# Local attention in the last stage: zero-padded values as the stationary operand, probabilities turned with a diagonal of reciprocal sums

## The edit

- The values are kept twice as wide: for each pair of heads two blocks of 128 columns, one with the first head in columns 0 to 63 and zeros beside it, one with the second head in columns 64 to 127. They become the stationary operand and the turned probabilities the moving one, so a pair's two heads add up into one 128x128 block of d_psO that already stands transposed. The transposes of the output go; ScalarE copies d_psO straight to d_oT.
- The row sums are no longer divided out behind the product. For every group VectorE takes two reciprocals per row, GpSimd multiplies the identity by them (d_diag), and a matmul of the probabilities with that diagonal turns and scales them at once. It stands where the transpose stood, one slot later.
- The products with the values come one slot later as well; probabilities have three buffers in place of two.

```diff
--- before.py
+++ after.py
@@ -1556,6 +1556,9 @@
 D_LG, D_LB, D_BA, D_BG, D_NCOL = 0, 1, 2, 2 + NFD, 2 + 2 * NFD
 
 
+PR_RING = 3
+
+
 def schedule_d():
 
 
@@ -1575,14 +1578,14 @@
         for g in range(8):
             place(at + g, ("score", q, g))
             place(at + g + 1, ("exp", q, g))
-            place(at + g + 2, ("turn_p", q, g))
-            place(at + g + 3, ("pv", q, g))
+            place(at + g + 1, ("norm_p", q, g))
+            place(at + g + 3, ("turn_p", q, g))
+            place(at + g + 4, ("pv", q, g))
     for q in range(UNITS):
         at = 8 * q
         for t in range(TPS):
             last = at + 4 * t + 3
-            place(last + 3, ("norm_o", q, t))
-            place(last + 4, ("turn_o", q, t))
+            place(last + 4, ("take_o", q, t))
             place(last + 5, ("out_o", q, t))
         place(at + 15, ("shift", q), ("rstd_f", q))
         place(at + 16, ("norm_f", q))
@@ -1598,10 +1601,10 @@
                 place(at + 1 + 3 * t + part, ("project", q, t, part))
             for part in range(2):
                 place(at + 3 + 3 * t + 2 * part, ("turn_qk", q, t, part))
-    rank = ('score', 'exp', 'turn_p', 'pv')
+    rank = ('score', 'exp', 'norm_p', 'pv', 'turn_p')
     order = []
     for n in sorted(slots):
-        order += sorted(slots[n], key=lambda i: rank.index(i[0]) if i[0] in rank else len(rank))
+        order += sorted(slots[n], key=lambda i: 9 if i[0] == 'pv' and i[2] % 4 == 0 else rank.index(i[0]) if i[0] in rank else len(rank))
     return order
 
 
...
-        val = [sb(f"val{u}", [P, TPS, INNER_D]) for u in range(2)]
+        val = [sb(f"val{u}", [P, TPS, CD, 2, P]) for u in range(2)]
+        diag = [sb(f"diag{u}", [P, 2, P]) for u in range(PR_RING)]
...
-        prob = [[sb(f"prob{t}{u}", [P, 2, (t + 1) * P]) for u in range(2)] for t in range(TPS)]
+        prob = [[sb(f"prob{t}{u}", [P, 2, (t + 1) * P]) for u in range(PR_RING)] for t in range(TPS)]
...
         def prev(q, g):
 
             t, r = divmod(g, 4)
-            if r >= 2:
-                return q, g - 2
-            return (q - 1, 4 * t + r + 2) if q else None
-
+            back, r = divmod(4 * q + r - PR_RING, 4)
+            return (back, 4 * t + r) if back >= 0 else None
...
+                for u in range(PR_RING):
+
+                    g.wait_ge(s["set_up"], u + 3)
                     g.memset(prob[1][u][:, :, 0:WINDOW], 0.0).then_inc(s["set_up"], 1)
...
+                for u in range(2):
+                    g.wait_ge(s["set_up"], 2 * u + 3 + PR_RING)
+                    g.memset(val[u][:, :, :, 0, P // 2:], 0.0).then_inc(s["set_up"], 1)
+                    g.wait_ge(s["set_up"], 2 * u + 4 + PR_RING)
+                    g.memset(val[u][:, :, :, 1, 0:P // 2], 0.0).then_inc(s["set_up"], 1)
+                g.wait_ge(s["set_up"], 7 + PR_RING)
...
+                    elif it[0] == "norm_p":
+                        _, q, k = it
+                        n = N[it]
+                        t, c, _ = heads(k)
+                        g.wait_ge(s["rowinv_ready"], n + 1)
+
+                        g.wait_ge(s["t_full"], (TI[("turn_p",) + before(q, k, PR_RING)] + 1 if n >= PR_RING else 0) + SL)
+                        g.tensor_tensor(diag[n % PR_RING][:], ident[:].unsqueeze(1).broadcast_to([P, 2, P]),
+                                        rowinv[t][:, 2 * c:2 * c + 2].unsqueeze(2).broadcast_to([P, 2, P]),
+                                        ALU.mult).then_inc(s["diag_ready"], 1)
...
-                    a.wait_ge(s["rowinv_ready"], 2 * q + t + 1)
+                    if q:
+                        a.wait_ge(s["rowinv_ready"], N[("norm_p", q - 1, g)] + 1)
 
                     a.wait_ge(s["t_full"], (TI[("turn_p",) + prev(q, g)] + 1 if prev(q, g) else 0) + SL)
                     for j, h in enumerate(hh):
-                        ins = a.activation(prob[t][g % 2][:, j, k0:k1], psS[n % 2][:, j, k0:k1], ACT.Exp,
+                        ins = a.activation(prob[t][(4 * q + g % 4) % PR_RING][:, j, k0:k1], psS[n % 2][:, j, k0:k1], ACT.Exp,
                                            bias=bias[n % 2][:, j:j + 1], scale=inv[q % 2][t][:, 0, h:h + 1],
...
-                    elif kind == "turn_o":
-                        ps = full(it)
-                        a.activation(oT[:].rearrange("p c n -> p (c n)"), ps[:], ACT.Copy)\
-                            .then_inc(s["t_free"], 1)
+                    elif kind == "take_o":
+                        a.wait_ge(s["o_full"], O[it] + 1)
+                        a.activation(oT[:].rearrange("p c n -> p (c n)"), psO[:], ACT.Copy)\
+                            .then_inc(s["o_free"], 1)
...
-                            v.tensor_copy(val[q % 2][:, t, :], ps[:]).then_inc(s["q_free"], 1)
+                            halves = ps[:].rearrange("p (c j e) -> p c j e", c=CD, j=2)
+                            for j in range(2):
+                                ins = v.tensor_copy(val[q % 2][:, t, :, j, j * DHD:(j + 1) * DHD], halves[:, :, j, :])
+                            ins.then_inc(s["q_free"], 1)
...
-                    elif kind == "norm_o":
-                        _, q, t = it
-                        n = O[it]
-                        v.wait_ge(s["s_free"], S[("score", q, 4 * t + 3)] + 1 + SL)
-                        v.reciprocal(rowinv[t][:], rowsum[t][:]).then_inc(s["rowinv_ready"], 1)
-                        v.wait_ge(s["rowinv_ready"], n + 1 + SL)
-                        v.wait_ge(s["o_full"], n + 1)
-
-                        v.wait_ge(s["t_full"], SL + last_turn_o(it))
-                        v.tensor_tensor(heads3(o_n[:]), heads3(psO[:]),
-                                        rowinv[t][:].unsqueeze(2).broadcast_to([P, HEADS_D, DHD]), ALU.mult)\
-                            .then_inc(s["o_free"], 1)
+                    elif kind == "norm_p":
+                        _, q, k = it
+                        n = N[it]
+                        t, c, _ = heads(k)
+                        v.wait_ge(s["s_free"], S[("score", q, k)] + 1 + SL)
+                        if q:
+                            v.wait_ge(s["diag_ready"], N[("norm_p", q - 1, k)] + 1)
+                        v.reciprocal(rowinv[t][:, 2 * c:2 * c + 2], rowsum[t][:, 2 * c:2 * c + 2])\
+                            .then_inc(s["rowinv_ready"], 1)
...
                         t = heads(g)[0]
                         p.wait_ge(s["s_free"], S[("score", q, g)] + 1 + SL)
                         ps = bank(it)
+                        p.wait_ge(s["diag_ready"], N[("norm_p", q, g)] + 1)
                         for j in range(2):
                             for b in range(t + 1):
-                                ins = p.transpose(ps[:, (2 * j + b) * P:(2 * j + b + 1) * P],
-                                                  prob[t][g % 2][:, j, b * P:(b + 1) * P], ident[:])
+                                ins = p.matmul(ps[:, (2 * j + b) * P:(2 * j + b + 1) * P],
+                                               prob[t][(4 * q + g % 4) % PR_RING][:, j, b * P:(b + 1) * P], diag[N[("norm_p", q, g)] % PR_RING][:, j, :],
+                                               start=True, stop=True)
                         ins.then_inc(s["t_full"], 1)
                     elif kind == "pv":
                         g = it[2]
                         t, c, hh = heads(g)
                         turned_in(("turn_p", q, g))
                         if g % 4 == 0:
-                            p.wait_ge(s["o_free"], O[("norm_o", q, t)] + 1)
-                        for j, h in enumerate(hh):
+                            p.wait_ge(s["o_free"], O[("take_o", q, t)] + 1)
+                        for j in range(2):
                             for b in range(t + 1):
-                                ins = p.matmul(psO[:, h * DHD:(h + 1) * DHD], probT[g % 2][:, j, b, :],
-                                               val[q % 2][:, b, h * DHD:(h + 1) * DHD], start=(b == 0),
-                                               stop=(b == t))
+                                ins = p.matmul(psO[:, c * P:(c + 1) * P], val[q % 2][:, b, c, j, :],
+                                               probT[g % 2][:, j, b, :], start=(j == 0 and b == 0),
+                                               stop=(j == 1 and b == t))
                         if g % 4 == 3:
                             ins.then_inc(s["o_full"], 1)
-                    elif kind == "turn_o":
-                        _, q, t = it
-                        p.wait_ge(s["o_free"], O[("norm_o", q, t)] + 2)
-                        ps = bank(it)
-                        for c in range(CD):
-                            ins = p.transpose(ps[:, c * P:(c + 1) * P], o_n[:, c * P:(c + 1) * P], ident[:])
-                        ins.then_inc(s["t_full"], 1)
                     elif kind == "out_o":
                         _, q, t = it
-                        turned_in(("turn_o", q, t))
+                        p.wait_ge(s["o_free"], O[("take_o", q, t)] + 2)
```

(34 more changed lines are left out.)

## What the kernel has to compute

```python
def local_attention(q, k, v):          # per head, windows of 64
    ...
    sim = jnp.einsum('bhwid,bhwjd->bhwij', bq, bk)
    mask = (i < j) | (i > j + WINDOW) | (j == -1)
    sim = jnp.where(mask, -jnp.finfo(sim.dtype).max, sim)
    attn = jax.nn.softmax(sim, axis=-1)
    out = jnp.einsum('bhwij,bhwjd->bhwid', attn, bv)
    return out.reshape(b, h, n, d)

def _layer(x, wqkv, qs, ksc, wo, lg, lb, w1, b1, w2, b2):
    h = shift_token(x)
    q, k, v = jnp.split(h @ wqkv, 3, axis=-1)          # then cut in heads
    q, k = rotary_xpos(l2norm(q) * qs, l2norm(k) * ksc)
    o = local_attention(q, k, v)                       # heads side by side again
    x = x + o @ wo
    h = shift_token(x)
    h = (h - mu) / jnp.sqrt(var + 1e-05) * lg + lb
    a, g = jnp.split(h @ w1 + b1, 2, axis=-1)
    return x + (a * jax.nn.gelu(g, approximate=False)) @ w2 + b2
```

## Baseline

| what | value |
|---|---|
| measured time, median of 3 | 2278.96 us (2277.47 to 2282.62) |
| the profiled execution | 2278.32 us, span 2276.4 us |
| TensorE busy over the span | 1981.4 us (87%) |
| VectorE busy | 1714.8 us (75%) |
| ScalarE busy | 1647.2 us (72%) |
| GpSimd busy | 1263.4 us (56%) |
| last stage, steady part, 1900 to 2000 us | TensorE 88.8, VectorE 66.0, ScalarE 80.0, GpSimd 41.0 us busy, granted clock 1.00 |
| one unit, the same piece of the chain twice | 1985.90 to 2018.20 us |

### One profiled run, no edit

One profiled execution on the slowest core, in us unless ns is written; L12 is line 12 of the kernel. 1 busy time (PEld: TensorE's weight loads), 2 busy tenths in 40 slices (PEclk: granted clock), 3 DMA queues, 4 the chain that ended last, 5 costly groups with the idle time before them and its releaser, 6 DMA issues. The chain is left out here.

```text
span 2276.4 us, 40732 instructions
## 1 busy us (share of the span) xinstructions
PE 1981.4 (87%) x9638; PEld 1254.6 (55%) x9638; DVE 1714.8 (75%) x4069; ACT 1647.2 (72%) x5239; POOL 1263.4 (56%) x2137
## 2 busy tenths in 40 slices
PE   4899999999999999999997784949995888898886
PEld 2455555555555555555555463336652666666665
DVE  5999999899899989999995425068876666766673
ACT  3888888788888878888884231459962778787874
POOL 2566766676667667667666333048874434443440
PEclk9999999999999999999998797869996999999999
DMA  1000000000000000000000311102212000000000
GB/s 44 1 1 4 7 13 4 3 17 4 5 7 13 4 3 17 4 4 7 13 1 1 130 53 48 30 19 93 101 56 72 1 1 1 1 1 1 1 1 19
DMA packets 30509, 45.93 MB, mean 20 GB/s; under 512 B 9352, under 2 KB 21904, under 8 KB 29952
## 3 DMA queue, kind: packets, MB, share of 16 engines
q1 hardware_dynamic: 29008, 40.52, 5.6%
q0 software_dynamic: 1248, 2.59, 0.3%
HBM read 39.34 MB, written 5.32 MB: 20 GB/s over the span
## 5 line engine op out<-in xcount | busy, mean ns | idle before, releaser
L405 ACT ACTIVATE a_prob<-a_scores,a_negmax 128x256 f32<-128x256 f32 x1536 | 706.2, 479 | 122.0 <-DVE a_negmax L506 91.7
L506 DVE TENSOR_REDUCE a_negmax<-a_scores 128x2 f32<-128x512 f32 x768 | 525.5, 685 | 53.3 <-PE a_scores L628 44.8
L628 PE MATMUL a_scores<-a_km,a_qT 32*128 32x512 f32 x1536 | 436.3, 646 | 63.2 <-ACT a_prob L405 56.2
L639 PE MATMUL a_heads<-a_prob,a_diag 128*128 128x256 f32 x1536 | 391.3, 388 | 11.0 <-POOL a_diag L308 7.5
L308 POOL TENSOR_TENSOR a_diag<-ident,a_rowinv 128x256 f32<-128x256 f32 x384 | 240.9, 632 | 157.4 <-DVE a_rowinv L547 150.3
L405 ACT ACTIVATION_READ_ACCUMULATOR a_prob<-a_scores,a_negmax 128x1 f32 x1536 | 323.2, 210 | 0.0
L639 PEld LDWEIGHTS a_heads<-a_prob,a_diag 128*128 128x128 f32 x1536 | 280.5, 193 | 62.8 <-POOL a_diag L308 25.1
L628 PEld LDWEIGHTS a_scores<-a_km,a_qT 32*128 32x128 f32 x1536 | 117.3, 184 | 196.2 <-issue 98.3
L1374 DVE TENSOR_TENSOR_SCAN c_state<-c_decay,c_psD 128x1024 f32<-128x1024 f32 x64 | 146.1, 2286 | 34.2 <-PE c_psD L1477 23.3
L1238 POOL TENSOR_TENSOR c_du<-c_state,c_c_row 128x1024 f32<-128x1024 f32 x64 | 151.3, 2366 | 33.6 <-DVE c_state L1374 24.3
L486 DVE SCALAR_TENSOR_TENSOR a_sums<-a_prob,a_rowinv,a_sums 128x256 f32<-128x256 f32 x288 | 141.1, 490 | 29.0 <-DVE a_rowinv L547 2.0
(11 more groups left out here) (286 smaller groups left out, 4282.8 us busy)
## 6 DMA issues: line engine op xcount, KB each, us to landing
c_c_row<-c_rows SPq DMA_DIRECT2D x32, 512.0 KB, 3.6
a_w<-in_a_w SPq DMA_DIRECT2D x12, 256.0 KB, 2.6
b_w<-in_b_w SPq DMA_DIRECT2D x1, 2816.0 KB, 15.2
a_rows<-in_a_rows SPq DMA_DIRECT2D x12, 128.0 KB, 2.0
b_w<-in_b_w SPq DMA_DIRECT2D x1, 1536.0 KB, 18.2
d_wqkv<-in_d_wqkv SPq DMA_DIRECT2D x2, 768.0 KB, 5.7
b_rows_in<-in_b_blank SPq DMA_DIRECT2D x1, 1518.0 KB, 8.8
b_packed<-b_rows_in SPq DMA_DIRECT2D x5, 264.0 KB, 4.2
```

Source lines behind the costliest of these rows:

```text
L405: ins = a.activation(prob[part % RING][:, c, :], psS[part % 2][:, c, :], ACT.Exp, bias=negmax[part % 2][:, c:c + 1], accum_out=rowsum[part ...
L506: v.tensor_reduce(negmax[part % 2][:, hs], psS[part % 2][:, hs, :], AX.X, ALU.max, negate=True).then_inc(s["negmax_ready"], 1)
L628: p.matmul(psS[part % 2][:, h * BH:(h + 1) * BH, :], qT[u][rows, t * P:(t + 1) * P], km[u][rows, c:c + BH, :], start=True, stop=True)\
L639: ins = p.matmul(psH[:, t, :], diag[part % RING][:, h, :], prob[part % RING][:, h * BH + 1, :], start=(j == 0 and h == 0), stop=(j == HG - ...
```

## A guess before measuring

It took the last stage as bound by TensorE, the fullest engine, in a chain of waits with VectorE. +30 of TensorE, -22 of wait and +2 made +10, halved: 2284 us, range 2266 to 2303.

## Measured

New time over old: 1.0093, so slower.

| | time, us | against the kernel before |
|---|---|---|
| before | 2278.22 (2277.33 to 2282.62, 4 runs) | |
| changed | 2300.49 (2297.40 to 2302.61, 4 runs) | 1.0093, 95% interval 1.0074 to 1.0112 |

What follows compares the result with a forecast made beforehand.

Steps and rivals of the forecast that it cites:

- TensorE's work: Last stage: turning 63.5 to 107 us, products with the values 101 to 107, output transposes of 19.5 gone; sum +30 us.
- the +10 left: Whole kernel: +30 of TensorE, -22 of wait, +2 of ends; half taken, as some passes fall where TensorE waits anyway.
- the output's transposes: Last stage, TensorE: the transposes of the normalised output go, 19.5 us less.
- the wider products: Last stage, TensorE: products with the values keep 768 passes, go from 64 to 128 columns, 6 us more.
- the ends: Zeroing the values and one slot more at the end add perhaps 2 us.
- The wait for the normalised output: Last stage: TensorE's 21.9 us of waiting should vanish, since ScalarE copies the product straight out with a slot to spare.
- VectorE saves little: VectorE loses 0.70 us per token tile but gets eight reciprocals of about 0.21 us a unit in place of two.
- GpSimd has room for them, and two slots for each: Last stage: GpSimd gets 128 diagonal products of 632 ns, 81 us in all, with room and two slots for each.
- the slow side: Diagonals arriving late behind GpSimd's long powers could cost 1 us a unit, 2300 us; no chance of its own given.
- Zeroing and the later slot: Zeroing the values and the one slot more at the end: perhaps 2 us together.

## Looking back

### Why the prediction was right in its direction and short in its size

The forecast was 2284 us, slower, in a range of 2266 to 2303; measured were 2300.49 us, 0.93% over the kernel before (0.74 to 1.12). It had the range and the side, but the side for the wrong reason: the sum came out slower without the wait that made the kernel so. The step from 5 us to some 21 us was missed.

**The main cause.** The kernel became slower because TensorE waits for diagonals that GpSimd makes too late, behind a power of 2.92 us, and because turning by an f32 matmul takes twice the passes of a transpose. With the changed kernel's matmuls but a constant identity that nobody waits for, the time was 2284.02 us, 18 us less by the ratios (1.0014 against 1.0093); with transposes and the wait kept it was 2289.02 us, 13 us less; with transposes and no wait, 2268.35 us, 35 us less than the changed kernel and 0.6% under the kernel before. So of the three terms the wait costs 18 to 22 us, the second passes 13 to 17 us, and the rest of the change gains some 14 us.

**TensorE's work: right.** The forecast took a 128-column pass at 139 ns from the output projection, and from it 107 us for the 768 passes of the turn and 107 us for the products with the values. The profile has 107.9 and 107.7 us, and TensorE's sum grew by 31.9 us where 30 were forecast. The Trainium skill, "FP8 and Floating Point Precision", section "TensorE Precision Notes", gives true FP32 as 4 passes through the array. The trace records two matmul instructions for each f32 product and one for a transpose (768 against 384 entries for the same work), and a factor of two is all that it shows.

**What those passes cost: the term that was mis-sized one way.** The forecast set all 30 us against the wait that goes and then halved the +10 left, since some passes fall where TensorE waits anyway. By the runs, the 384 added passes of the turn, 44 us of busy time, cost 13 to 17 us, each of these uncertain by some 7. The halving was a guess on the total; it belonged on this term, and it needed to be more.

**What the rest gains: mis-sized the other way, and luck.** Everything but the turn's passes was forecast at some -33 us: 22 for the wait that goes, 19.5 for the output's transposes, less 6 for the wider products and 2 for the ends. With transposes in the turn and no wait for a diagonal the kernel took 0.6% less than the kernel before, 14 us. So both terms were put at more than twice what they brought, and the errors nearly cancelled. With all that the sum counts but no wait for a diagonal (identity matmuls), the time was 1.0014 of the kernel before (0.9993 to 1.0035), 3 us where the forecast had 5: near it, but not surely slower at all. What made the kernel clearly slower is the wait, which the sum had at nothing.

**The wait for the normalised output: right.** It was to vanish, and went from 21.9 us to nothing; the 0.8 us left ahead of these products are nearly all a wait for turned probabilities. ScalarE's copy holds TensorE once, for 0.7 us ahead of the output projection, as in the kernel before.

**VectorE saves little: right, for another reason in part.** The forecast said that eight reciprocals in place of two eat up most of what the normalisation freed. They take 164 ns each, 21.0 us in all, where the normalisation took 22.1 and its reciprocals 6.4, so 7.5 us came free. VectorE's sum stayed at 1714 us chiefly because two other groups grew: the small product that makes the bias of the exponentials from 20.6 to 27.8 us, at the same count and shape, and the copies of the values from 21.9 to 23.8. That small product took 21.4 us where no diagonals were made and 21.0 where VectorE made them all, so its growth comes with the diagonals on GpSimd; by what way, no run shows. Taking reciprocals and diagonals out wholly, where nobody waited for them, shortened the last stage by 0.5 us.

**"GpSimd has room for them, and two slots for each": the step that failed.** The room is there: GpSimd was busy for 55.6 of 100 us. The two slots were not. GpSimd takes its work in the order of the list, and the third group's diagonal stands behind the power of 2.92 us and the multiplication of the keys. That order could be read in the code, and the power's price in the trace of the kernel before:

```profile
L1773 POOL TENSOR_TENSOR d_inv<-d_ss,minus_half 128x16 f32<-128x16 f32 x32 | 93.1, 2910 | 3.5
```

The prediction named it as the slow side, 1 us a unit and 2300 us, but left it out of the sum. Against the kernel with identity matmuls and no wait, measured were 0.73 us a unit (33.18 against 32.45), 8.8 us in twelve units, and 10.7 us in the filling beside it (108.1 against 97.4). With one diagonal of eight, the third group's, moved to VectorE, the whole kernel took 2294.37 us, 0.38% less than the changed one, and the steady unit fell from 33.18 to 32.45 us, exactly as with no wait at all. That shows that in the steady part it was the place behind the power and not a lack of time.

**Zeroing and the later slot: 2 us forecast, not measured apart.** The first projection of the last stage came 0.6 us later than before, but among the eight profiled kernels that zero the values it came at 1723.8 to 1739.1 us, so this shows nothing. The end was 3.1 us longer, and that holds the added passes too.

**The filling, 7.9 us longer, was in no term.** With no waits for diagonals it took 97.4 us, less than the 100.2 us before, so the waits are its cause as well. Up to its end the chain of the changed kernel has seven powers, that of the kernel before three, and that with identity matmuls and no wait three again; with the third group's diagonal on VectorE it has five and takes 105.2 us.

### What to carry to other kernels

Busy shares say whether an engine has room, not when an item is done: for each item that moves to a shared engine, look at what stands ahead of it in that engine's order and add the longest of these to its latency, in slots. A transpose replaced by an f32 matmul that also scales doubles the entries on TensorE, so the scaling is paid there. And where two engines take turns on the chain, added work on one costs a part of its length, here 13 to 17 of 44 us, and each edit should be priced by a run without it.

### What the runs showed of the hardware

A transpose, a 64-column and a 128-column f32 pass cost TensorE nearly the same inside a row of them: on the chain four transposes took 0.44 us, eight 64-column passes 0.84 and eight 128-column passes 0.89, so 110, 105 and 111 ns each. Busy time over the count gives more, 165, 132 and 140 ns (63.5/384, 101.1/768 and 107.7/768), and the more the shorter the rows: eight 128-column passes were busy for 1.05 us, which is seven times 0.111 and one full duration of 0.277, and four for 0.61. Doubling the columns with zeros added 6.6 us on 768 passes. The mean recorded duration of a 128x128 f32 transpose was 274 ns before. It agrees with the some 275 ns within a kernel that the Trainium skill, "TensorE: Matmul & The Clock Gate", "Part 4: PE-mode transpose", gives for 128x128 bf16; as the chain shows, it is no measure of what one more adds. The same product of 128x256 took 614 ns on GpSimd and 425 ns on VectorE.
